# Softmax of a cross-attention: shift on VectorE, whole exponentials on ScalarE, row sums on TensorE

## What was changed

ScalarE no longer subtracts each head's least score inside the exponential. VectorE subtracts it for half a batch in one instruction into SBUF, and ScalarE takes one exponential over that half, 616 columns. The score banks are free after the subtraction. The sums are no longer made on VectorE: twelve more matmuls per batch, against a 0/1 matrix (`row_head`), give them already spread over the head's rows; VectorE takes the reciprocal of that 128 x 128 block and multiplies. The sum's VectorE reduction, the widening and the copy on ScalarE and the transpose on TensorE are gone. The transposed probabilities get a second buffer. The router of the first round now handles one step at a time: the first two inside the attention loop (passes 13 to 15), the third and fourth in units 1 to 8 of the mixture. The small preparations at the start are reordered, and some single steps of the passes change place.

```diff
-    PAIRS = STEPS // 2
+    ROUTES = [(i,) for i in range(NC)] + [(i, i + 1) for i in range(NC, STEPS, 2)]
...
+        LG_AT = (13, 15)
+        CWT0_AT = 15
+        GATE0_SLOT = 13
+        ROUTER0_SLOT = 13
+        WEIGHTS0_SLOT = 14
...
+        LOGITS_AT = {1: 2, 5: 3}
+        ROUTER_AT = {2: 2, 6: 3}
...
             def exponentials(b, half):
 
-                act.wait_ge(least_done, 2 * b + half + 1)
                 if b >= 2 and half == 0:
                     written(act, ("PT", b - 2, 2))
-                    act.wait_ge(den_done, b - 1)
-                for h in range(2 * HQ * half, 2 * HQ * (half + 1)):
-                    q, j = h // HQ, h % HQ
-                    t = nc.scalar.activation(prob[:, b % 2, h * M:(h + 1) * M], ps[:, SC + q, j * M:(j + 1) * M],
-                                             ACT.Exp, scale=-1.0, bias=least[:, b % 2, h:h + 1])
-                t.then_inc(exp_done, 1)
+                act.wait_ge(sub_done, 2 * b + half + 1)
+                nc.scalar.activation(prob[:, b % 2, 2 * half * HM:2 * (half + 1) * HM],
+                                     shifted[:, half, :, :].rearrange("p q n -> p (q n)"),
+                                     ACT.Exp, scale=-1.0).then_inc(exp_done, 1)
 
             def move_pt(b, g):
 
                 written(act, ("PT", b, g))
-                if b >= 1:
-                    act.wait_ge(pv_done, b)
-                nc.scalar.activation(probT[0:RP, PG * g:PG * (g + 1), :],
+                if b >= 2:
+                    act.wait_ge(pv_done, b - 1)
+                nc.scalar.activation(probT[0:RP, b % 2, PG * g:PG * (g + 1), :],
                                      bank(("PT", b, g))[0:RP, :].rearrange("p (c l) -> p c l", l=L),
                                      ACT.Copy).then_inc(job_act, 1)
-
-            def widen_rden(b):
-
-                act.wait_ge(rden_done, b + 1)
-                if b >= 2:
-                    act.wait_ge(rT_done, b - 1)
-                nc.scalar.activation(rden_w[:, b % 2, :].rearrange("p (h d) -> p h d", h=H),
-                                     rden[:, :].unsqueeze(2).to_broadcast([P, H, DH]), ACT.Copy).then_inc(rw_done, 1)
-
-            def move_rT(b):
-
-                act.wait_ge(rT_done, b + 1)
-                if b >= 2:
-                    act.wait_ge(oT_ready, b - 1)
-                nc.scalar.activation(rT_sb[:, b % 2, :], acc(b)[:, L:2 * L], ACT.Copy).then_inc(rT_moved, 1)
 
             def split_w(p):
...
-            def denominators(b):
-
-                dve.wait_ge(exp_done, 2 * b + 2)
-                nc.vector.tensor_reduce(den[:, :], prob[:, b % 2, :].rearrange("p (h m) -> p h m", m=M), AX.X,
-                                        ALU.add).then_inc(den_done, 1)
-                dve.wait_ge(den_done, b + 1)
+            def shift(b, half):
+
+                scores = ps[:, SC + 2 * half:SC + 2 * half + 2, 0:HM].rearrange("p q (h m) -> p q h m", m=M)
+                dve.wait_ge(least_done, 2 * b + half + 1)
                 if b >= 1:
-                    dve.wait_ge(rw_done, b)
-                nc.vector.reciprocal(rden[:, :], den[:, :]).then_inc(rden_done, 1)
+                    dve.wait_ge(exp_done, 2 * b + half - 1)
+                nc.vector.tensor_tensor(shifted[:, half, :, :].rearrange("p q (h m) -> p q h m", m=M), scores,
+                                        least[:, b % 2, 2 * HQ * half:2 * HQ * (half + 1)].rearrange("p (q h) -> p q h", q=2)
+                                        .unsqueeze(3).to_broadcast([P, 2, HQ, M]), ALU.subtract).then_inc(sub_done, 1)
 
             def normalise_o(b):
 
-                dve.wait_ge(rT_moved, b + 1)
+                dve.wait_ge(pv_done, b + 1)
+                nc.vector.reciprocal(rT_sb[:, :], acc(b)[:, L:2 * L]).then_inc(rec_done, 1)
+                dve.wait_ge(rec_done, b + 1)
                 if b >= 2:
                     dve.wait_ge(wo_done, b - 1)
-                nc.vector.tensor_tensor(oT_sb[:, b % 2, :], acc(b)[:, 0:L], rT_sb[:, b % 2, :], ALU.mult).then_inc(oT_ready, 1)
+                nc.vector.tensor_tensor(oT_sb[:, b % 2, :], acc(b)[:, 0:L], rT_sb[:, :], ALU.mult).then_inc(oT_ready, 1)
...
@@ -1054,7 +1093,7 @@
                     moved(pe, ("Q", c))
                     pe.wait_ge(k_stage, 3 * b + 3)
                 if b >= 1:
-                    pe.wait_ge(exp_done, 2 * b - 1 + half)
+                    pe.wait_ge(sub_done, 2 * b + half - 1)
                 for n, (qs, ks) in enumerate(passes):
                     for q in (2 * half, 2 * half + 1):
                         rows = slice(32 * q, 32 * q + 32)
...
-                        t = mm(acc(b)[32 * q:32 * q + 32, 0:L], v_st[0:n, c % 2, k, :, b % TC * NQ + q],
-                           probT[0:n, KC * q + k, :], start=k == 0, stop=k == KC - 1)
+                        mm(acc(b)[32 * q:32 * q + 32, 0:L], v_st[0:n, c % 2, k, :, b % TC * NQ + q],
+                           probT[0:n, b % 2, KC * q + k, :], start=k == 0, stop=k == KC - 1)
+                for k in range(KC):
+                    n = rows_of[k]
+                    for q in range(NQ):
+                        t = mm(acc(b)[32 * q:32 * q + 32, L:2 * L], row_head[0:n, k, :, :].rearrange("p h d -> p (h d)"),
+                               probT[0:n, b % 2, KC * q + k, :], start=k == 0, stop=k == KC - 1)
                 t.then_inc(pv_done, 1)
-
-            def transpose_rden(b):
-
-                pe.wait_ge(rw_done, b + 1)
-                tr(acc(b)[:, L:2 * L], rden_w[:, b % 2, :], ident[:, :]).then_inc(rT_done, 1)
...
             def logits(q):
 
-                if q == 0:
-                    claim(("LG", 0))
+                if q < 2:
+                    claim(("LG", q))
                     pe.wait_ge(wg_split, 2)
-                pe.wait_ge(x_split, 2 * q + 2)
-                if q >= 1:
-                    pe.wait_ge(gate_step, GATE_OPS * q)
-                r = 2 * q // NC
+                if q == 2:
+                    pe.wait_ge(x1_done, B - 1)
+                pe.wait_ge(x_split, ROUTES[q][-1] + 1)
+                if q >= 3:
+                    pe.wait_ge(gate_step, GATE_OPS * (q - 1) + 2)
+                r = ROUTES[q][0] // NC
                 wg = wg_s[:, r, :, :].rearrange("p s e -> p (s e)")
```

More of the change, by code:

```diff
@@ L270, in flamingo_gated_block @@
         XT_AT = (10, 12)
[L272 to L283, removed]
+        LG_AT = (13, 15)
[3 more added lines that the diff above has]
+        WEIGHTS0_SLOT = 14
+        ROUTER1_SLOT = 15
+        R_CTX = 0
+        R_K = 0
+        R_XN = 1
+        R_Q = 1
+        R_LOW = 2
+        R_V = 3
+        W_LAG = 1
         turn = [0]
@@ L291, in flamingo_gated_block @@
         for b in range(B):
-            first, second = between(b)
+            c, r = b // TC + 1, b % TC
             next_job(("PT", b, 0), "act")
-            for key, reader in first:
-                next_job(key, reader)
+            if c < NC and r == R_CTX:
+                next_job(("CTX", c), "act")
+            if b in LG_AT:
+                next_job(("LG", LG_AT.index(b)), "router")
+            if c < NC and r == R_XN:
+                next_job(("XN", c), "act")
             next_job(("PT", b, 1), "act")
             next_job(("PT", b, 2), "act")
-            for key, reader in second:
-                next_job(key, reader)
-        next_job(("CWT", 0), "cwT")
-        next_job(("XT", 2), "act")
+            if c < NC and r == R_Q:
+                next_job(("Q", c), "dve")
+            if c < NC and r == R_V:
+                next_job(("V", c), "act")
+            if b in XT_AT:
+                next_job(("XT", XT_AT.index(b)), "act")
+            if b == CWT0_AT:
+                next_job(("CWT", 0), "cwT")
+            if c < NC and r == R_K:
+                next_job(("K", c), "act")
+        next_job(("XT", 2), "act")
+        next_job(("CWT", 1), "cwT")
+        reads("COLS", "act")
+        reads("W", "act")
+        reads(("CTX", 0), "act")
+        reads(("XN", 0), "act")
+        reads(("K", 0), "act")
+        reads(("V", 0), "act")
+        reads(("Q", 0), "dve")
+        reads("BO", "dve")
+        for b in range(B):
+            c, r = b // TC + 1, b % TC
+            reads(("PT", b, 0), "act")
+            if c < NC and r == R_CTX:
+                reads(("CTX", c), "act")
+            if c < NC and r == R_XN:
+                reads(("XN", c), "act")
+            reads(("PT", b, 1), "act")
+            if c < NC and r == R_K:
+                reads(("K", c), "act")
+            reads(("PT", b, 2), "act")
+            if c < NC and r == R_V:
+                reads(("V", c), "act")
+            if b in XT_AT:
+                reads(("XT", XT_AT.index(b)), "act")
+            if c < NC and r == R_LOW:
+                reads(("Q", c), "dve")
+        reads(("XT", 2), "act")
         def moved(eng, key):
-            reader, n = jobs[key][1:3]
+            reader, n = jobs[key][1], read_no.get(key)
             if reader == "act":
```

(171 more changed lines are left out.)

199 lines of the change are left out of this document (101 added, 98 removed).

## The program it belongs to

```
k, v = (kv[..., :dh], kv[..., dh:])
att = softmax(einsum('blhd,bmhd->blmh', q, k) * scale, axis=2)
out = einsum('blmh,bmhd->blhd', att, v).reshape(b, l, d)
x = x + tanh(g_xattn) * (out @ Wo.T + bo)
for r in range(R):                      # on the layer norm of x
    logits = flat @ Wg[r] + bg[r]
    cw = weights of the two largest logits, by softmax
    y = gelu(flat @ W1[e] + b1[e]) @ W2[e] + b2[e]     # every expert e
    cur = cur + sum_e cw[e] * y[e]
```

## Where the time went without the edit

| what | value |
|---|---|
| time, median of 2 runs | 529.43 us (527.07 to 531.78) |
| the profiled execution's own time | 526.18 us |
| its span, first to last instruction | 524.4 us |
| TensorE matmul (PE) busy | 484.7 us (92%) |
| ScalarE (ACT) busy | 403.3 us (77%) |
| VectorE (DVE) busy | 371.1 us (71%) |
| GpSimd (POOL) busy | 80.5 us (15%) |
| mean granted TensorE clock | 0.948 |

### Its profile

How to read it: one execution, slowest core, us unless ns; L and a number is a source line. 1 busy time by engine, 2 the same in 40 slices (tenths; PEclk the granted TensorE clock), 3 DMA queues, 4 the chain that set the end, 5 groups by cost and what they waited for, 6 DMA issues and landing times.

```text
span 524.4 us, 8431 instructions
## 1 busy us (share of the span) xinstructions
PE 484.7 (92%) x2607; PEld 388.1 (74%) x2607; DVE 371.1 (71%) x717; ACT 403.3 (77%) x913; POOL 80.5 (15%) x127
## 2 busy tenths in 40 slices
PE   4697878777996999999999999999999999999996
PEld 3466655566885888888888888888888888888884
DVE  6448585875584686877697777769677866976775
ACT  3689899987594677887788778878887887878873
POOL 5535668744050000000000000000000000000000
PEclk9568899986798999999999999999999999999999
DMA  5500000000040030021004001300400040040001
GB/s 141 173 1 14 2 13 2 13 1 2 3 160 2 1 136 27 1 82 81 1 1 162 0 1 38 126 0 2 161 1 1 3 160 1 1 155 29 21 1 40
DMA packets 12530, 23.07 MB, mean 44 GB/s; under 512 B 3425, under 2 KB 9414, under 8 KB 10438
## 3 DMA queue, kind: packets, MB, share of 16 engines
q1 hardware_dynamic: 11104, 22.05, 11.9%
q10 hardware_dynamic: 1382, 0.49, 0.4%
HBM read 20.72 MB, written 1.18 MB: 42 GB/s over the span
## 4 chain that ended last, share of the span: by engine, by line
PE 82%; ACT 9%; DVE 4%; issue 3%; DMA 0%; SPq 0%; ACTq 0%; DVEq 0%
PE ps L1163 12%; PE ps L1165 12%; PE ps L1164 12%; PE ps L1151 11%; PE ps L1152 11%; PE ps L1150 11%; ACT prob L578 6%; PE ps L1073 3%; PE ps L1061 2%; ACT probT L587 2%; PE ps L1088 2%; PE ps L1128 2%; PE ps L1127 1%; DVE least L761 1%; DVE den L767 1%
## 5 line engine op out<-in xcount | busy, mean ns | idle before, releaser
L683 ACT ACTIVATE g_sb<-ps,cols 128x512 f32<-128x512 f32 x256 | 175.3, 685 | 80.1 <-PE ps L1152 79.4
L810 DVE TENSOR_TENSOR h_lo<-g_sb,h_hi 128x512 fp32r<-128x512 f32 x256 | 170.2, 688 | 80.4 <-ACT h_hi L690 80.4
L690 ACT ACTIVATE h_hi<-g_sb 128x512 fp32r<-128x512 f32 x256 | 153.8, 629 | 0.0
L1163 PE MATMUL ps<-h_hi,w_hi 128*128 128x512 f32 x256 | 104.1, 407 | 0.0
L1165 PE MATMUL ps<-h_hi,w_lo 128*128 128x512 f32 x256 | 102.3, 399 | 0.0
L1164 PE MATMUL ps<-h_lo,w_hi 128*128 128x512 f32 x256 | 102.1, 399 | 0.0
L1151 PE MATMUL ps<-x_lo,w_hi 128*128 128x512 f32 x256 | 101.6, 397 | 0.0
L1150 PE MATMUL ps<-x_hi,w_hi 128*128 128x512 f32 x256 | 101.5, 397 | 0.0
L1152 PE MATMUL ps<-x_hi,w_lo 128*128 128x512 f32 x256 | 101.5, 396 | 0.0
L578 ACT ACTIVATE prob<-ps,least 128x77 f32<-128x77 f32 x256 | 59.8, 394 | 6.2 <-DVE least L761 6.1
L1165 PEld LDWEIGHTS ps<-h_hi,w_lo 128*128 128x128 f32 x256 | 48.9, 191 | 11.9
(11 more groups left out here) (120 smaller groups left out, 475.7 us busy)
## 6 DMA issues: line engine op xcount, KB each, us to landing
cwb_even<-cw_rows SPq DMA_DIRECT2D x8, 1024.0 KB, 5.6
cwb_odd<-cw_rows SPq DMA_DIRECT2D x8, 1024.0 KB, 5.8
x_sb<-in_x_dram SPq DMA_DIRECT2D x4, 256.0 KB, 5.3
w_in<-in_L_ffn_W_dram SPq DMA_DIRECT2D x1, 1024.0 KB, 5.8
out_dram<-xn SPq DMA_DIRECT2D x4, 256.0 KB, 2.3
ctx_sb<-in_ctx_dram ACTq DMA_DIRECT2D x4, 115.5 KB
v_st<-v_sb SPq DMA_DIRECT2D x8, 38.5 KB
cw_rows<-cwT SPq DMA_DIRECT2D x8, 16.0 KB, 1.4
```

Of the source, the lines that this page charges most:

```text
L683: nc.scalar.activation(g_sb[:, k, :], ps[:, k, :], ACT.Gelu_apprx_tanh, bias=b1_c[:, e * NF + k:e * NF + k + 1]).then_inc(gelu_done, 1)
L690: nc.scalar.activation(h_hi[:, u % 2, k, :], g_sb[:, k, :], ACT.Copy).then_inc(hi_done, 1)
L810: nc.vector.tensor_tensor(h_lo[:, u % 2, k, :], g_sb[:, k, :], h_hi[:, u % 2, k, :].bitcast(F32), ALU.subtract).then_inc(lo_done, 1)
L1163: mm(yb, w2_hi[:, w], hh, start=k == 0, stop=False)
```

## Expected

ScalarE was taken to bound attention, with TensorE binding after. Gains of 6 to 7 (loop), 4 (hole), 3 (passage) and 2 (start), minus 3 us, sum to 12 to 13 us less: 514 us, range 502 to 525.

## Timing with the edit

Faster: a run takes 3.7% less time than it did.

The changed kernel takes 504.83 us (median of 11 runs, 503.26 to 511.19) against 526.98 us before (10 runs, 520.75 to 532.4): 22 us less by the medians. The ratio of the times is 0.9625, 95% interval 0.9579 to 0.967, so it is faster beyond the noise. Ratios here are taken from each kernel's undisturbed runs alone, and since the old kernel's runs differ by up to 12 us, medians stand beside them.

A forecast was written before the change was run, and what follows sets the result against it.

The forecast's parts named there:

- The sum: Whole kernel: gains in attention, router, passage and start, minus early added matmuls, come to 12 to 13 us less.
- first step: Attention, 55 to 95 us: ScalarE binds, 38.5 of 40 us busy; it falls from 6.1 to about 3.1 us a batch.
- the loop's gain: Attention loop: a batch goes from about 6.3 to 5.9 us, 6 to 7 us over 16 batches.
- The loads of the new attention: Attention, per batch: TensorE 5.7 us, VectorE about 5.2, ScalarE about 3.1.
- ScalarE's price per exponential: Attention on ScalarE: 16 exponentials, 3.8 us a batch, replaced by two of 616 columns at 0.8 us each.
- What binds after: Attention after the change: TensorE binds at 5.7 us a batch; with some waiting a batch takes 5.9 us.
- VectorE's chain of subtraction and reciprocal: Attention: in series with TensorE under lasting low clock, 7.0 us a batch, 11 us lost, 531 us; slower overall 0.07.
- The three added prices: Attention: two subtractions about 0.75 us each, wider reciprocal 0.8 us more, second weighted-value matmuls 0.9 us a batch.
- The hole at the mixture's start: 160 to 170 us, TensorE works 5.95 of 10 us; routing by single steps removes the hole, gaining 4 us.
- The passage to the mixture: Between attention and mixture: two routers drawn into the loop shorten it by about 3 us.
- the earlier start: Start of the kernel: starting earlier gives 2 us.
- added matmuls at the low clock of the first batches: Start, granted clock 0.60: added matmuls cost about 1 us in each of three batches, minus 3 us.

## Review

### Why the prediction was right or wrong

The forecast was 514 us, a gain of 12 to 13 us, with a range of 502 to 525; the measured median is 504.83 us, inside the range, and the gain 22 us by the medians, or 3.75% by the ratio. The direction was right and the gain was put too low. The sum gives 514 us if it is taken off the profiled execution's 526.18 us; taken off the median of 529.43 us that stood beside it, it gives 517.

**The cause.** The main cause is ScalarE's work per batch in attention. Before the change ScalarE was busy 72.1 of the 78.6 us of 11.5 batches, and 16 exponentials were 3.8 of its 6.3 us a batch. With nothing but the 16 exponentials replaced by two of 616 columns (and the shift left out), the old kernel took 509.4 us in place of 526.9, and a batch 5.77 us in place of 6.83, which is 12.2 us over the 11.5 batches, at nearly the same granted clock (0.92 and 0.93). The complete new attention with the old router took 508.8 us against 528.4. The forecast's first step, that ScalarE binds and is freed, was right.

**The term that was mis-sized.** The forecast put the old pace at 6.3 us a batch and the new one at 5.9, and so the loop's gain at 6 to 7 us over 16 batches. In the profiled executions the old pace was 6.83 and that of the new attention, with the old router, 6.10: 11.5 batches gained 8.4 us and not 4.6. Two things lie in that. One is a count. The forecast had got the old pace by dividing 40 us by the instructions that lay in a window, 19 copies at three per batch. Such a count is off by up to one copy at an edge: the 96 exponentials in the same window, at 16 per batch, say 6.0 batches, 6.7 us (and by six batches the forecast divided their time). The error of 0.4 us is as large as the gain that was sought. The other is the clock, which the forecast left out here: the old loop ran at a mean of 0.93, the new one at 1.00. Four batches that both ran at the full clock took 27.8 and 26.5 us, 0.3 us a batch less, which is about the gain forecast, with both paces higher than forecast. The other 7.1 us lie where the old kernel's clock was 0.88 and 0.92, and how much of them the clock took stays open. The loads of the new attention were forecast well on the two engines that matter: TensorE 5.62 us a batch (forecast 5.7), VectorE 5.53 (5.2); ScalarE's was 3.96 (3.1).

**ScalarE's price per exponential.** The forecast treated the gain as one of the number of instructions. The new exponentials also lose the per-head bias. With 16 exponentials put back into the changed kernel, but reading already shifted scores, each took 0.171 us against 0.237 before, ScalarE stayed at 81% of the stretch, and the kernel's median was only 3.5 us higher, across two comparisons. That the scores then come from SBUF does not explain it: the wide exponential took 0.684 us from the score banks and 0.715 us from SBUF. The bias does: of two plain copies of 128 x 512 from PSUM, the one that adds a bias column took 0.687 us and the one without 0.598. The Trainium skill, "ScalarE: Activation LUTs", section "What ACT_TABLE_LOAD costs", says that an instruction takes 186 ns plus 0.833 ns a column, that a bias read from a column of SBUF adds about 93 ns, and that neighbours overlap by about 93 ns. An estimate by that page gives 0.25 us for 77 columns with such a bias, 0.157 without, and 0.699 for 616 columns; the traces agree within a tenth, with 0.237, 0.171 and 0.684 to 0.715.

**What binds after.** The forecast said TensorE, and named VectorE's chain of subtraction and reciprocal as the danger. With the 0.95 us reciprocal replaced by a copy of 0.28 us, two batches at the full clock went from 13.3 to 13.0 us while VectorE's work in them fell from 10.9 to 9.6 us; TensorE was busy 12.2 us. The reciprocal does not bind, and TensorE's share fits the forecast; that TensorE binds was not shown by a run of its own. The three added prices are still visible in the loop: the attention with whole exponentials and none of them ran at 5.77 us a batch, the complete one at 6.10.

**The hole at the mixture's start.** Forecast 4 us; the wait of TensorE for the last split was 4.0 us, and with only the mixture's router changed to single steps the time between the first and the last down product fell by 5.7 us (374.1 to 368.4). Of these, 2.9 us are TensorE's idle time, and 2.8 us are nearly the same matmuls done in less time, at a mean granted clock of 1.00 where it had been 0.94 over the first 62 us. The forecast had the wait right and left out the low clock behind it. On the clock of the whole kernel, 528.4 to 524.0 us, this part is too small against the spread of the old kernel's runs to be held apart from zero.

**The passage to the mixture.** The forecast gave 3 us to a shorter passage, by drawing two routers into the attention loop. The passage, from VectorE's last search for the least scores to the mixture's first down product, did shorten, but not by that: it took 22.0 us before, 17.5 with the routers left in their old place and 17.7 with them drawn in. In the old kernel with nothing but two wide exponentials in place of 16 it took 16.8 us, and there the 124 matmuls that had kept TensorE busy 20.4 us at a clock of 0.61 took 15.1 us at 0.90. So the gain came with the clock. Both traces of the old attention show a low clock there (0.61 and 0.62) and four with whole exponentials a higher one (0.70 to 0.90); why was not tested. The first router drawn in costs the loop 2.0 us, in the step where VectorE works on it. Taken together, the routers' whole rearrangement was worth 3.8 us by the medians (508.8 to 505.0), where the forecast had 4 and 3.

**Two terms that no run shows.** The forecast added 2 us for the earlier start and took off 3 us for added matmuls at the low clock of the first batches. VectorE's ninth search for the least scores (two per batch) starts at 42.9 us before and at 43.0 and 43.3 us in two executions of the changed kernel; but it starts at 40.5 us with the new attention and the old router, and at 44.6 us in another execution of the old attention. Single executions scatter by as much as either term.

So the forecast fell short by the loop, where the count and the clock are mixed, by the passage's clock, by the hole's after-effect and by 2 us of the mixture told of below. The profiled executions do not divide the typical 22 us more finely.

### What to carry to other kernels

Take the pace of a loop from the distance between one instruction's first and last start over many rounds, not from the count of instructions in a window: the difference sought here was no larger than the error of the count. Then compare paces at the same granted clock: four batches at the full clock gained 0.3 us each where the whole loop gained 0.7. When an engine runs many small instructions with a bias read from memory, price the instruction, the bias and the columns apart; taking out the bias alone may suffice, though the old kernel was not tried with only that. Before moving work from one engine to two others, try how far the smallest relief goes: here two wide exponentials gave 17.5 us, the whole change 22, and in the loop the work that keeps the softmax shifted took a third of a microsecond a batch back.

### What the runs showed that was not expected

**The clock's record can start late.** The page of the changed kernel gives a granted clock of 1.00 between 20 and 40 us, but the durations say otherwise. Two pieces of the chain of waits of the changed kernel, the same eight transposes (start us, us, what):

```profile
23.40 1.97 PE ps L1112 x8
...
41.25 1.12 PE ps L1112 x8
```

At 23 us they take 1.8 times as long as at 41 us: the engine was at its lower level of 1.2 GHz, as before (0.60 in the mean of that stretch). The durations decide, not the digit, and the mean clocks of whole executions are not compared here for this reason.

**The clock falls at other places each time.** The kernel before and the one with only the mixture's router changed run the same instructions through attention. Two stretches of the second:

```profile
110.30:121.40 11.10, 11.10 (x72) 9.01 (x71) 6.46 (x11) 8.52 (x32) 4.44 (x7) 0.50 0.00 0
121.40:144.40 23.00, 20.84 (x143) 17.40 (x142) 10.85 (x35) 12.64 (x43) 6.24 (x9) 0.50 0.00 1
```

There TensorE is at the low level for 34 us, and busy throughout the first 11; in the kernel before, the stretch from 111.1 to 121.4 us was at the full one, and VectorE's last search for the least scores started at 121.5 us, here at 127.5. So an execution of one and the same code shifts by some microseconds, which is a likely source of the old kernel's spread of 12 us. The Trainium skill, "TensorE: Matmul & The Clock Gate", section "What's actually happening", says of the clock that "the default state is throttled, and activity releases the throttle"; the 11 us of a fully busy engine at the low level do not follow from that sentence alone.

**The mixture's up products are a little quicker.** Without the hole being touched, the mixture takes 372.1 us from its first to its last down product with the new attention, and 374.1 us with the old one, in the kernel before as in the one with only the exponentials made whole. The means of the up matmuls are 390 to 395 ns against 394 to 395. Their code and shapes are the same; that the tiles of the new attention put others at different places is only a guess, and it was not tried.
